# Patch embedding in a five-stage kernel: two taps stacked in the partition halves, and loads and text in another order

**Profile.** One profiled execution on the slowest core, in us unless ns is written; L12 is line 12 of the kernel. 1 busy time (PEld: TensorE's weight loads), 2 busy tenths in 40 slices (PEclk: granted clock), 3 DMA queues, 4 the chain that ended last, 5 costly groups with the idle time before them and its releaser, 6 DMA issues. The chain is left out here.

```text
span 1123.0 us, 18062 instructions
## 1 busy us (share of the span) xinstructions
PE 979.7 (87%) x7190; PEld 582.8 (52%) x7190; DVE 743.3 (66%) x1375; ACT 440.1 (39%) x644; POOL 251.3 (22%) x172
## 2 busy tenths in 40 slices
PE   2689976699999988999997799999679999999996
PEld 0234445467776744545453477777534444444442
DVE  1799968744545567676767488888756676666651
ACT  1010035323333344444444123323245656566653
POOL 1000035144344350000001144344222221111100
PEclk9699989899999999999999799999889999999999
DMA  8976020000000000000000000000065555585554
GB/s 184 197 169 138 0 62 27 1 4 1 1 1 1 1 29 1 1 1 1 1 1 1 15 15 29 29 29 15 3 139 128 118 133 123 125 182 127 121 124 96
DMA packets 42178, 66.69 MB, mean 59 GB/s; under 512 B 30800, under 2 KB 32816, under 8 KB 40304
## 3 DMA queue, kind: packets, MB, share of 16 engines
q1 hardware_dynamic: 41600, 64.89, 25.8%
q10 hardware_dynamic: 432, 0.59, 0.2%
q0 software_dynamic: 64, 0.07, 0.0%
HBM read 60.14 MB, written 5.36 MB: 58 GB/s over the span
## 5 line engine op out<-in xcount | busy, mean ns | idle before, releaser
L425 POOL TENSOR_TENSOR ln_rs<-ln_ve,nhalf 128x12 f32<-128x12 f32 x44 | 100.6, 2287 | 317.5 <-DVE ln_ve L382 218.9
L1365 ACT ACTIVATE hc<-ps 128x768 f32<-128x768 f32 x176 | 133.0, 807 | 78.3 <-PE ps L613 78.0
L613 PE MATMUL ps<-zc,gw1x 64*64 64x384 f32 x1408 | 132.9, 493 | 9.2 <-DVE zc L1086 9.2
L624 PE MATMUL ps<-hc,gw 64*64 64x384 f32 x1408 | 129.2, 482 | 0.0
L1086 DVE SCALAR_TENSOR_TENSOR zc<-ztm,cS 128x768 f32<-128x768 f32 x88 | 99.8, 1149 | 41.1 <-DMA cS<-router_weights 37.3
L1035 DVE TENSOR_TENSOR hc<-hact,ps 128x768 f32<-128x768 f32 x88 | 83.8, 953 | 55.3 <-PE ps L549 34.2
L1644 PE MATMUL ps<-ring,ident 128*128 128x512 f32 x224 | 99.1, 603 | 5.5 <-DVE ring L1743 2.5
L888 DVE TENSOR_TENSOR zs<-sig,ps 128x768 f32<-128x768 f32 x44 | 41.9, 954 | 84.7 <-PE ps L323 67.9
L1331 ACT ACTIVATE hact<-ps,fb 128x768 f32<-128x768 f32 x88 | 74.4, 897 | 53.5 <-PE ps L539 53.5
L624 PEld LDWEIGHTS ps<-hc,gw 64*64 64x64 f32 x1408 | 53.8, 133 | 59.7 <-issue 55.6
L613 PEld LDWEIGHTS ps<-zc,gw1x 64*64 64x64 f32 x1408 | 50.1, 134 | 60.8 <-issue 58.9
(11 more groups left out here) (238 smaller groups left out, 1696.9 us busy)
## 6 DMA issues: line engine op xcount, KB each, us to landing
cS<-router_weights SPq DMA_DIRECT2D x88, 384.0 KB, 8.7
rows<-in_x_rows_dram SPq DMA_DIRECT2D x24, 528.0 KB, 11.3
tabc<-in_tables_dram SPq DMA_DIRECT2D x11, 384.0 KB, 3.0
out_dram<-hid SPq DMA_DIRECT2D x8, 384.0 KB, 10.5
xch<-in_x_dram SPq DMA_DIRECT2D x2, 1024.0 KB, 10.2
lnbuf<-in_x_dram SPq DMA_DIRECT2D x2, 1024.0 KB, 21.6
wdyn<-dynamic_weights SPq DMA_DIRECT2D x8, 144.0 KB, 3.2
out_dram<-hid SPq DMA_DIRECT2D x4, 256.0 KB, 3.7
```

The source lines that it names most:

```text
L425: p.tensor_tensor(ln_rs[:, par], ln_ve[:, par], nhalf[:, :], ALU.pow).then_inc(S(ph + "rs_ready"), 1)
L613: mm = pe.matmul(ps[half[f], 2 * (u % 2) + h, 0:TW], gw1x[half[h], P * e + 64 * f:P * e + 64 * f + 64], zc[half[h], k, :], start=True, sto ...
L624: mm = pe.matmul(ps[half[h], ZX + r, 0:TW], gw2[half[r], e, :], hc[half[r], u % 4, h, :], start=(e == 0), stop=(e == 7), skip_group_check= ...
L1365: s.activation(hc[:, u % 4], ps[:, b:b + 2, 0:TW], ACT.Relu).then_inc(S("xh_act"), 1)
```

**Starting point.**

| what | value |
|---|---|
| median of 3 runs | 1125.37 us (1125.1 to 1126.29) |
| the profiled execution's own time | 1124.79 us |
| its span in the profile | 1123.0 us |
| granted TensorE clock, mean | 0.967 |
| PE, DVE, ACT busy over the span | 979.7, 743.3, 440.1 us |
| 30 to 40 us: PE busy, granted clock | 2.73 us, 0.50 |
| 40 to 50 us: PE busy, DVE busy, granted clock, DMA rate | 7.59 us, 9.93 us, 0.69, 220 GB/s |
| 100 to 120 us: PE busy, DVE busy, granted clock | 20.00 us, 19.93 us, 1.00 |
| second conv on PE, from its first matmul to the next identity matmul | 71.02 to 77.78 us |
| last copy of the image embedding on ACT begins | 150.19 us |

**Task.**

```python
y = einsum('oc,bchw->bohw', conv1_w, x) + conv1_b
y = relu((y - bn_mean) * (bn_gamma * rsqrt(bn_var + 1e-5)) + bn_beta)
wdyn = einsum('ok,bkhw->bohw', conv2_w, y) + conv2_b           # 9 weights a pixel
patches = unfold(x)                                            # 9 shifts, zero padding
h = einsum('bckhw,bkhw->bchw', patches, wdyn).reshape(b, h*w, c)

u, a, c = U_w[pos], A_w[ids], C_w[ids]                         # text, [4, 32, 64]
for _ in range(3):
    p = softmax(einsum('bsd,btd->bst', a, u))
    u = einsum('bst,bsd->btd', p, c) + u
txt = layernorm(u) @ W.T + b
h = concatenate([h, txt], axis=1)
```

**Patch.** Nine terms a batch in a ring of six, one product each, and no sums on DVE. Terms 0 to 2 (kernel row 2) are as before: two channel halves in the partition halves, summed by the 128x128 identity. For terms 3 to 8 the partition halves hold two kernel rows (0 and 1) of one channel half; PE sums them with `stack`, a 128x64 matrix of two stacked identities, into PSUM partitions 0 to 63 for one channel half and 64 to 127 for the other. The rows of a batch come in the same six loads of 528 KB, in two tiles; their order, that of the image and of the stores of the weights changes, small weights are packed into two arrays, and the text chain is interleaved with the first conv and the first terms.

```diff
-RING = 5
-TERMS = (((1, 0),), ((1, 1),), ((1, 2), (2, 0)), ((2, 1),), ((0, 0), (0, 1)), ((0, 2),), ((2, 2),))
-NTERM = len(TERMS)
+RING = 6
+NTERM = 9
...
 # SyncE
-            for dst, src in ((w1c, "conv1_blocks"), (w2c, "conv2_blocks"), (bnv[:, 0:5], "bn_columns"), (w2b, "conv2_column")):
-                sp.dma_start(dst[:, :], A[src]).then_inc(S("embw_in"), 16)
             sp.dma_start(ids[:, :], ...)
-            xch_load(0)
-            ...                                  # 8 loads of text weights
-            rows_load(0)
+            sp.dma_start(convp[:, :], A["conv_pack"]).then_inc(S("embw_in"), 16)
+            sp.dma_start(textp[:, :, :], A["text_pack"]).then_inc(S("txt_in"), 16)
+            xch_half(0)
+            xch_half(1)
+            rows_single(0)
+            sp.wait_ge(S("wdt_ready"), 2)
+            for j in range(2, 4):
+                ...                              # two of the eight stores of the weights
             wdyn_load(0)
+            rows_pairs(0)
             wdyn_load(1)
-            rows_load(1)
+            rows_single(1)
+            rows_pairs(1)
             xch_load(1)
...
             for b in (2, 3):
                 sp.wait_ge(S("term_ready"), NTERM * (b - 1))
-                rows_load(b)
                 wdyn_load(b)
+                rows_single(b)
+                rows_pairs(b)
 # PE, add_terms(b)
-                for n in range(NTERM):
+                for n in range(3):
                     k = NTERM * b + n
                     pe.wait_ge(S("term_ready"), k + 1)
                     for q in range(4):
                         mm = pe.matmul(ps[:, base + q, :], ident[:, :], ring[:, k % RING, 8 * q:8 * q + 8, :], ...)
+                    mm.then_inc(S("term_used"), 1)
+                for n in range(3, NTERM, 2):
+                    k = NTERM * b + n
+                    pe.wait_ge(S("term_ready"), k + 2)
+                    for q in range(4):
+                        for c2 in range(2):
+                            mm = pe.matmul(ps[64 * c2:64 * c2 + 64, base + q, :], stack[:, :], ring[:, (k + c2) % RING, 8 * q:8 * q + 8, :], ...)
...
-            conv(0)
-            ...                                  # text chain: turn, scores, values x3, then the projection
+            conv_first(0, 0)
+            conv_second(0, 0)
+            ...
+            text_turn(0)
+            conv_first(0, 1)
+            text_scores(0)
+            conv_second(0, 1)
+            text_values(0)
+            for r in range(1, 3):
+                text_turn(r)
+                text_scores(r)
+                text_values(r)
             add_terms(0)                         # the last two text steps stand inside
-            conv(1)
+            conv_first(1, 0)
+            conv_first(1, 1)
+            conv_second(1, 0)
+            conv_second(1, 1)
 # DVE
-                    term = tap(ring[:, k % RING], u, *taps[0])
-                    if len(taps) == 2:
-                        link(term)
-                        link(tap(pair_b[:, :, :], u, *taps[1]))
-                        term = v.tensor_tensor(ring[:, k % RING], ring[:, k % RING], pair_b[:, :, :], ALU.add)
-                    term.then_inc(S("term_ready"), 1)
+                    tap(b, n, ring[:, k % RING]).then_inc(S("term_ready"), 1)
+                    if k in text_after:          # {0: text_norm, 1: text_scale, 4: text_turn, 7: text_bias}
+                        text_after[k]()
```

More of the change, by code:

```diff
@@ L118, in build @@
         with embed:
-            rows = sb("rows", [P, 2, 3, CP, XW], F32, embed)
+            rowsA = sb("rowsA", [P, 2, 2, CP, XW], F32, embed)
+            rowsB = sb("rowsB", [P, 2, CP, XW], F32, embed)
             xch = sb("xch", [P, HH * WW], F32, embed)
@@ L123, in build @@
             wdT = sb("wdT", [P, 2, 512], F32, embed)
-            wdyn = sb("wdyn", [P, 2, KK, WW], F32, embed)
+            wdyn = sb("wdyn", [P, 2, 6, WW], F32, embed)
             ring = sb("ring", [P, RING, CP, WW], F32, embed)
[L126 to L130, removed]
-            tx = {n: sb("tx_" + n, s, F32, embed) for n, s in dict(
-                a=[P, D], c=[P, D], u=[P, D], uT=[D, P], aT=[D, P], s=[P, TXT], p=[P, TXT], m=[P, 8],
-                g=[P, D], b=[P, D], wT=[D, D], ob=[P, D], z=[P, D], zT=[D, P], o=[P, D], q=[P, D]).items()}
+            stack = sb("stack", [P, HH], F32, embed)
+            convp = sb("convp", [P, 80], F32, embed)
+            w1c, w2c, w2b, bnv = convp[:, 0:32], convp[:, 32:64], convp[:, 64:65], convp[:, 65:75]
+            textp = sb("textp", [P, 5, D], F32, embed)
+            tx = {n: sb("tx_" + n, s, F32, embed) for n, s in dict(
+                a=[P, D], c=[P, D], uT=[D, P], aT=[D, P], s=[P, TXT], p=[P, TXT], m=[P, 8],
+                z=[P, D], zT=[D, P], o=[P, D], q=[P, D]).items()}
+            for n, k in enumerate(("u", "g", "b", "ob")):
+                tx[k] = textp[:, n]
+            tx["wT"] = textp[0:D, 4]
             ids = sb("tx_ids", [P, 1], I32, embed)
@@ L1478, in _, with rows_single, rows_pairs @@
         def _(sp):
[L1479 to L1482, removed]
+            def rows_single(b):
+                for c2 in range(2):
+                    sp.dma_start(rowsB[64 * c2:64 * c2 + 64, b % 2], A["x_rows"][b, c2, 2:2 + HH]).then_inc(S("taps_in%d2" % (b % 2)), 16)
+            def rows_pairs(b):
+                for c2 in range(2):
+                    for s2 in range(2):
+                        sp.dma_start(rowsA[64 * s2:64 * s2 + 64, b % 2, c2], A["x_rows"][b, c2, s2:s2 + HH]).then_inc(S("taps_in%d%d" % (b % 2, c2)), 16)
@@ L1484, in xch_load, with xch_half @@
+            def xch_half(r):
+                for u in range(2):
+                    n = slice(2048 * r, 2048 * r + 2048)
+                    sp.dma_start(xch[64 * u:64 * u + 64, n], A["x"][u].rearrange("c h w -> c (h w)")[:, n]).then_inc(S("xch_half%d" % r), 16)
             def xch_load(pair):
                 for u in range(2):
-                    sp.dma_start((xch, xch2)[pair][64 * u:64 * u + 64, :], A["x"][2 * pair + u].rearrange("c h w -> c (h w)")).then_inc(S("xch_in"), 16)
+                    sp.dma_start(xch2[64 * u:64 * u + 64, :], A["x"][2 * pair + u].rearrange("c h w -> c (h w)")).then_inc(S("xch_half1"), 16)
@@ L1488, in wdyn_load @@
             def wdyn_load(b):
                 sp.wait_ge(S("wd_stored"), 16 * 8 * (b // 2 + 1))
+                k0 = KK * (b % 2)
                 for c2 in range(2):
-                    sp.dma_start(wdyn[64 * c2:64 * c2 + 64, b % 2], wd_dram[b // 2, KK * (b % 2):KK * (b % 2) + KK].rearrange("k h w -> h k w")).then_inc(S("wd_in%d" % (b % 2)), 16)
-            for dst, src in ((w1c, "conv1_blocks"), (w2c, "conv2_blocks"), (bnv[:, 0:5], "bn_columns"), (w2b, "conv2_column")):
-                sp.dma_start(dst[:, :], A[src]).then_inc(S("embw_in"), 16)
+                    sp.dma_start(wdyn[64 * c2:64 * c2 + 64, b % 2, 3:6], wd_dram[b // 2, k0 + 6:k0 + 9].rearrange("k h w -> h k w")).then_inc(S("wd_in%d" % (b % 2)), 16)
@@ L1496, in _ @@
+                for s2 in range(2):
+                    sp.dma_start(wdyn[64 * s2:64 * s2 + 64, b % 2, 0:3], wd_dram[b // 2, k0 + 3 * s2:k0 + 3 * s2 + 3].rearrange("k h w -> h k w")).then_inc(S("taps_in%d0" % (b % 2)), 16)
             sp.dma_start(ids[:, :], A["x_txt"].rearrange("b (s o) -> (b s) o", o=1)).then_inc(S("ids_in"), 16)
-            xch_load(0)
-            for b in range(B):
-                sp.dma_start(tx["u"][TXT * b:TXT * b + TXT, :], A["L0_txt_U_w"][0:TXT, :]).then_inc(S("txt_in"), 16)
@@ L1501, in _ @@
-            for dst, src in (("g", "L0_txt_ln_g"), ("b", "L0_txt_ln_b"), ("ob", "L0_txt_b")):
-                sp.dma_start(tx[dst][:, :], A[src].partition_broadcast(P)).then_inc(S("txt_in"), 16)
-            sp.dma_start(tx["wT"][:, :], A["txt_WT"]).then_inc(S("txt_in"), 16)
-            rows_load(0)
+            sp.dma_start(convp[:, :], A["conv_pack"]).then_inc(S("embw_in"), 16)
+            sp.dma_start(textp[:, :, :], A["text_pack"]).then_inc(S("txt_in"), 16)
+            xch_half(0)
+            xch_half(1)
@@ L1505, in _ @@
+            rows_single(0)
+            sp.wait_ge(S("wdt_ready"), 2)
+            for j in range(2, 4):
+                h0 = 8 * (4 + j)
+                sp.dma_start(wd_dram[0, :, h0:h0 + 8, :].rearrange("k h w -> k (h w)"), wdT[32 * j:32 * j + 2 * KK, 1, :]).then_inc(S("wd_stored"), 16)
             wdyn_load(0)
+            rows_pairs(0)
             wdyn_load(1)
-            rows_load(1)
+            rows_single(1)
+            rows_pairs(1)
             xch_load(1)
@@ L1606, in _, with conv_first, conv_second @@
             CONV, WD, TXB = 4, 6, 7
-            pe.wait_ge(S("embw_in"), 16 * 4)
+            pe.wait_ge(S("embw_in"), 16)
             pe.wait_ge(const_ready, 1)
[L1610 to L1630, removed]
+            def conv_first(pair, r):
+                k = 2 * pair + r
+                if pair:
+                    pe.wait_ge(S("xch_half1"), 64)
```

(200 more changed lines are left out.)

**After the run.** New time over old: 0.990, so faster.

The changed kernel takes 1114.41 us (median of 4 runs, 1114.08 to 1115.59) against 1125.83 us of the kernel before (4 runs, 1125.1 to 1126.91): 11.4 us less, ratio 0.990 with a 95% interval of 0.9883 to 0.9917. The profiled execution has a span of 1112.3 us against 1123.0, and a mean granted clock of 0.964 against 0.967.

The account below looks back on a forecast made before the run. The prediction took DVE and PE as both almost saturated where the change acts, with PE slightly above DVE afterwards. Sum: 1125.4 - 10 (PE) - 12 (earlier start) + 4 (image wait) + 2 (uneven terms) = 1109 us, range 1101 to 1117.

Parts of the forecast that it names:

- the uneven terms: Ring of six: full terms take PE 3.5 us against 2.3, pairs DVE 4.6 against 3.9; hidden only in part, 2 us lost.
- A pair of half tiles at 0.97 us: Price on PE of two overlapping 128x64 matmuls of 512 columns; 48 pairs were to take 46.6 us.
- the forecast 10: PE's work where the change acts falls to 89 us instead of 99, slightly above DVE: 10 us gained.
- The start 12 us earlier: Products on DVE start at about 28 us instead of 40.08, through reordered text, conv and weight store: 12 us gained.
- Only 4 us of it given back to the second image: Second image, behind all rows of batches 0 and 1, lands near 60 us; PE reaches it at about 56: 4 us lost.
- The rival that was named: Half tiles on PE do not overlap: 48 more matmuls of 0.86 us add 41 us, about 1140; chance of slower 0.04.

**Why the prediction was right, and where its steps missed.**

The forecast was 1109 us in a range of 1101 to 1117; the changed kernel took 1114.41 us, inside the range and 5.4 us above the likeliest time. The direction and the mechanism on PE were right: half tiles run in pairs, and PE stays the limit of the batches. The rest of the sum came out less well. Between the profiled executions, PE gave 9.4 us where 10 were forecast, the earlier start less the wait for the image 4.1 where 8 were, the uneven terms cost nothing where 2 us were put down, and 2.9 us were lost behind the embedding, where nothing was: 10.7 us in the spans, 11.4 in the medians. The errors partly cancel, and that the sum lies in the range is in part luck.

The main cause of the measured 11.4 us is PE's work in batches 1 to 3. The change turns seven terms a batch, two of them summed on DVE, into nine without sums, and PE adds six of them with half tiles (128x64). PE is busy without a gap in these batches, and two 128x64 matmuls go through the array in the time of one full one: 24 of them (48 records) took 10.52 us where 12 full matmuls (24 records) took 10.57. That makes 21.0 us a batch instead of 24.1, 9.4 us over three. It is shown by undoing each side. With the new terms and the old order of loads, conv and text the kernel took 1110.6 us, 15.3 us less than before. With the old terms and the new order it took 1121.25 us, 4.6 us less. With nine terms that were not stacked it took 1144.43 us (one run), 31.0 us of PE a batch. So the terms carry the gain, and the new order, worth 4.6 us with the old terms, cost 3.8 us on top of the new ones. That DVE had to be relieved as well was not tried alone; it follows from its rows, as eleven operations of 2.28 to 2.29 us are 25.1 us a batch, more than the 21.0 us that PE now needs, and nine are 20.6.

The Trainium skill, "TensorEngine Tiling (Array Packing)", section "Theoretical Speedup", gives up to a factor of 2 for a dimension of at most 64, so that by that page a pair costs one full matmul at best. The trace agrees (10.52 against 10.57 us).

**A pair of half tiles at 0.97 us: too dear.** The estimate came from tiles of 32 columns in the conv and from an expert stage of another shape. A pair took 10.52 / 12 = 0.877 us, and all pairs 42.5 us and not 46.6. PE's busy time thus fell by 12.0 us (99.1 to 87.1) and not by 10; but only the share of batches 1 to 3 counted, as batch 0 ended in a wait for the image. That 9.4 lies so near to the forecast 10 is luck, two errors against each other.

**The start 12 us earlier: right in itself.** The products began at 28.15 us, with 28 predicted and 40.08 before. With the packed loads kept and the order put back they began at 37.61 us, so 9.5 us come from the order (the text chain beside the conv, the conv on the first half image, the paired rows held back) and 2.5 from the packed and halved loads; within the order nothing was tried apart.

**Only 4 us of it given back to the second image: this step failed most.** It was put that the image lands near 60 us and PE comes at 56. PE came at 55.6 us and the image at 66.3, so PE waited 10.7 us. The forecast left out what the new order does to the loads: before, all six loads of rows of batch 0 were queued ahead of the weights' way through DRAM; now four of them stand behind it, and the DMA moved 87 GB/s from 20 to 30 us, where the kernel before moved 218. Then 7.7 MB were issued from 26.6 us on, the image last. At 218 GB/s that is 35 us, so by this estimate it could not land before 62; in the last 6 us before its landing the rate was lower still, 180, 148 and 21 GB/s over stretches of 2 us. The second conv began only 4.7 us sooner than before, and of that 0.6 us went again because its first layer ran partly at 1.2 GHz behind the idle time (3.34 us instead of 1.92). Nor are the 4.7 us the early start's own: with the new terms in the old order the conv began 6.6 us sooner than before, with the old terms in the new order 4.5. In all three the image set its start. Loading the image ahead of the rows of batch 1, one line moved, removed the wait and gave 1105.6 us, 8.8 us less. So with this wait removed the change is worth 20.3 us (1125.9 to 1105.6), and as built 11.4.

**2 us for a ring that hides the uneven terms only in part: it cost nothing.** PE had no gap in batches 1 to 3, and its gap of 0.9 us in batch 0 lay ahead of the longer wait for the image. DVE waited 14.6 us for free slots around and behind the second conv, without holding PE up.

**Nothing forecast behind the embedding: 3 us were lost there.** The kernel was 13.6 us ahead at the end of the embedding, 14.2 at the first expert stage and 10.7 at the end of the span. The same matmuls of that stage took 8.2 us instead of 5.1, at a granted clock of 0.61 to 0.71 where the kernel before had 1.00, with the same idle time of 2.24 us ahead of them. With the new terms in the old order they took 5.1 us, and with the image loaded earlier 6.6, at a granted clock of 0.66. One execution of each kernel was traced. What decides which of them is granted the lower clock there was not tried and stays open.

**The rival that was named, half tiles that do not overlap, at 1140 us,** did not come true. The kernel without stacking, which has just that PE work, took 1144.43 us, so its time was about right; its 48 more full matmuls, put at 41 us of PE, made the kernel 30.0 us slower than the changed one, as those of batch 0 fell into the wait for the image (1.9 us were left of 10.7).

**What to carry to other kernels.**

An earlier start is worth what the next shared resource lets through: list the loads in the order of issue, add the bytes ahead of each, and compare the landing with the moment its reader now arrives, before counting the gain. Where PE is the engine without gaps, half tiles of 64 columns were a real halving here, so that sums could move from DVE to PE and PE's time fell even so (24.1 to 21.0 us a batch), while the same move with full tiles took 31.0 us a batch. Two changes in one kernel are best also tried apart: here the new order helped the old terms and hurt the new ones. "Ordered by need" has to look past the first reader: an image that opens the next phase was needed before rows that DVE could wait for.

**What the runs showed of the hardware that was not expected.**

- Going to and fro between the full array and half tiles showed no cost: runs of 10.57 and 10.52 us follow each other at 73.64, 84.14 and 94.59 us. The Trainium skill, "TensorEngine Tiling (Array Packing)", section "Key Properties", says that a change of tiling mode drains the array. No gap is to be seen between these runs.
- The same matmuls behind the same idle time of 2.24 us were granted 2.4 GHz in one kernel (5.1 us) and 1.2 GHz for a part of 8.2 us in another. This moved what follows by 3.1 us, a quarter of the whole result.
- Behind a wait of 10.7 us the next matmuls on PE were slower: 3.34 us for the first layer of the conv where it took 1.92 us behind a wait of 1.4 us or none. With the wait removed the lower clock came a little later instead: behind the second layer, in which PE was busy 2.1 of 4.8 us, 24 records took 12.26 us and not 10.57.
